# One order per operation in a four-layer graph network: own lags, own banks, a row factor, a repeated column, two exponentials and a masked minimum

## What was changed

- Each operation of each engine has its own lag (the step in which it works on pair 0) in `LAGS`, from 0 to 4 on TensorE and VectorE and up to 6 and 7 on ScalarE and for the store. The order of the operations on each engine and the banks of the 33 products are new. Most of the waits that an operation's place in the order implies are left out.
- a: the row term leaves the scores on TensorE. VectorE makes it as a product with a repeated row, summed over the features (`aR`), ScalarE takes its exponential (`aE`), and VectorE multiplies it into the row sum and the reciprocal (`aH1`).
- k: TensorE takes the column of `ks`, repeated 128 times, against the identity in place of `ones` against a diagonal matrix. The leaky relu and its exponential become two exponentials on ScalarE, of z and 0.2 z, and their maximum on VectorE. The division by the row sum (`kNm`) and the last normalization (`yN`) are on ScalarE.
- h: q is scaled by -1/8 when it is copied; a masked minimum is the bias of the exponential, and the four negations of a step are gone.
- m: the low part of x is made by GpSimd.

```diff
-STAGE = {"m": 0, "a": 1, "h": 2, "k": 3}
+LAGS = {
...
+    "tensor": {0: """mW1 mW0 mA1 mA0""",
+        1: """aXT aG aV aS aPV0 aPV1""",
+        2: """x2T k0 q1 k1 q0""",
+        3: """S1 S0 v1 v0 T10 T11 T00 PV1 T01 PV0""",
+        4: """out1 out0 kXT y20 y21 ksj y010 y011 kT Ty0 Ty1 TT0 TT1"""},
...
+        def program(engine, name, step, setup=None):
+            prologue = DEPTH[name] + 1
+            for t in range(prologue):
+                step(t)
...
+            with engine.Fori(prologue, pairs) as t:
+                step(t)
+            for t in range(pairs, pairs + DEPTH[name]):
+                step(t)
...
-                    for c in range(C):
-                        product3(b[:, 0:G * N], part(Wrow, every, c), part(xT["a"], every, c), c == 0, False, True)
...
-                        mm = pe.matmul(bank_of("k_sj")[:, g * N:(g + 1) * N], ones[:], diag[:, g], start=True, stop=True)
+                        mm = pe.matmul(bank_of("ksj")[:, g * N:(g + 1) * N], ks[:, g, 1:2].broadcast_to([128, 128]), ident[:], start=True, stop=True)
...
+                if on("aE"):
+                    act.activation(aer[:], ar[:], ACT.Exp, bias=cq_col[:, 0:1])
...
-                    act.activation(kz[:], kl[:], ACT.Exp).then_inc(S["k_e"], 1)
+                        act.activation(kl[:, g], bank_of("ksj")[:, g * N:(g + 1) * N], ACT.Exp, bias=ks[:, g, 0:1])
+                        last = act.activation(kl5[:, g], bank_of("ksj")[:, g * N:(g + 1) * N], ACT.Exp, bias=ks5[:, g:g + 1], scale=SLOPE)
...
+                        last = act.activation(kt[:, g], kw[:, g], ACT.Copy, scale=krden[:, g:g + 1])
...
+                        last = act.activation(y[:, g], hh["k"][:, g], ACT.Identity, bias=shift["k"][:, g:g + 1], scale=rstd["k"][:, g:g + 1])
...
-                        last = dve.tensor_scalar(diag[:, g], ident[:], ks[:, g, 1:2], None, ALU.mult)
...
-                        dve.tensor_scalar(kt[:, g], kw[:, g], krden[:, g:g + 1], None, ALU.mult).then_inc(S["k_tr"], 1)
...
-                    dve.scalar_tensor_tensor(out=kl[:], in0=kw[:], scalar=SLOPE, in1=kw[:], op0=ALU.mult, op1=ALU.max).then_inc(S["k_leaky"], 1)
+                    dve.tensor_tensor(kz[:], kl[:], kl5[:], ALU.max).then_inc(S["kE"], 1)
...
-                    dve.tensor_scalar(hnmx[:, g, heads], hmx[:, g, heads], -(DH ** -0.5), None, ALU.mult).then_inc(S["h_nmx"], 1)
...
+                        last = dve.tensor_tensor_reduce(hs[:, 1, h], bank_of("Se1")[:, m * N:(m + 1) * N], mpos[:, 1],
+                                                        1.0, BIG, ALU.add, ALU.min, hmn[:, 1, h:h + 1])
...
+                        last = dve.tensor_tensor(aden[:, g:g + 1], bank_of(f"aPV{g}")[:, D:D + 1], aer[:, g:g + 1], ALU.mult)
...
+                        last = dve.tensor_tensor_reduce(aprod[:, g], x1[:, g], wrow_bc[:], 1.0, 0.0, ALU.mult, ALU.add, ar[:, g:g + 1])
```

More of the change, by code:

```diff
@@ L54 @@
 SLOPE = 0.2
-STAGE = {"m": 0, "a": 1, "h": 2, "k": 3}
-PRODUCTS = [
[5 rows of a table removed]
+LAGS = {
+    "sync": {0: """Lx0T LadjT0 Lx0""",
+        1: """LadjT1""",
+        2: """Ladj2""",
+        3: """Lmask""",
[7 rows of a table added]
+    "scalar": {0: """mAhi mXhi""",
+        1: """mE1 mE0""",
+        2: """aXhi aXf aE aGT aVhi aEx aPhi ex""",
+        3: """hXhi ek0 eq1 ek1""",
+        4: """eq0 E10 E11 ev1 E00 ev0 E01 eT10 eT11 eT00 eT01 ohi1 ohi0""",
+        5: """kXhi kyhi0 kyhi1 kz kNm kThi k1hi0 k1hi1""",
+        6: """yN"""},
+    "vector": {0: """mL1 mL0 mH1 mH2 mN aR""",
+        1: """aXlo aVlo aH1 aH2""",
+        2: """aN hXlo""",
+        3: """x10 x00 x11 x01 M10 M11 M00 M01 olo1 olo0""",
+        4: """hH1 hH2 hN kXlo ks kylo1 kE kW kylo0 kTlo k1lo0 k1lo1 kH1 kH2"""},
+    "gpsimd": {0: """mXlo mAlo""",
+        1: """mR x1b aP aPlo""",
+        2: """aRs""",
+        3: """exs gM x2b mix""",
+        4: """hRs""",
+        5: """kRs"""},
+}
@@ L77 @@
[L77 to L100, removed]
+CLAIMED = {
[7 rows of a table added]
+}
@@ L155, in build @@
         rstd = {s: sb("rstd_" + s, G) for s in "mahk"}
+        shift = {s: sb("shift_" + s, G) for s in "mahk"}
         xT = {s: parts("xT_" + s, C, G * N) for s in "mahk"}
@@ L207, in build, with bank_of @@
         mcolg = maskT.rearrange("n (p g) -> p n g", g=G)
-        bank_A, bank_rows, bank_cols = [bank[b] for b in range(8) if b not in (BANK["m_xW0"], BANK["m_xW1"])][:3]
+        bank_A, bank_rows, bank_cols = (bank[b] for b in (0, 1, 3))
         every = slice(None)
+        def bank_of(product):
+            return bank[BANK[product]]
         def as_f32(t):
@@ L274, in _, with setup @@
[L274 to L284, removed]
+            def setup():
+                load_weight("in_m", wm_in, wm)
+                load_weight("in_p", wq_in, wq)
+                load_weight("in_p", wk_in, wk)
+                load("in_p", vec_in[:], columns)
+                load_weight("in_q", wkv_in, wkvT)
+                load("in_q", kab_col[:], kab.unsqueeze(0).broadcast_to([128, 1]))
+                load_weight("in_a", wv_in, wvT)
+                load_row("in_a", bv_bc[:], bv.unsqueeze(0))
+                load("in_h", wqkv_in, wqkv.rearrange("(c p) (i n) -> p c i n", p=128, i=3))
+                load_weight("in_h", wo_in, wout)
+                load_row("in_h", bout_bc[:], bout.unsqueeze(0))
+                for k in range(HOPS):
+                    load_weight("in_k", wk3_in[:, k], wk3[k])
+                    load_row("in_k", bk3_in[:, k], bk3[k:k + 1, :])
@@ L285, in step, with n, pair, on @@
+            def step(t):
+                def n(op):
+                    return t - LAG[op] + 1
+                def pair(op):
+                    return t - LAG[op]
+                def on(op):
+                    return active(op, t)
+                def later(op):
+                    return not isinstance(t, int) or t > LAG[op]
+                if on("Lx0T"):
+                    if later("Lx0T"):
+                        sp.wait_ge(S["mXlo"], n("Lx0T") - 1)
                     gate()
-                    load_mask(p + 1)
@@ L301, in step @@
+                if on("Ladj3"):
+                    if later("Ladj3"):
+                        sp.wait_ge(S["kW"], n("Ladj3") - 1)
                     gate()
[L302 to L305, removed]
+                    sp.dma_start(adj3[:].rearrange("p g n -> p (g n)"), adj[pair("Ladj3")]).then_inc(S["Ladj3"], 16)
+                if on("Ladj2"):
+                    if later("Ladj2"):
+                        sp.wait_ge(S["exs"], n("Ladj2") - 1)
@@ L317, in step @@
[L317 to L329, removed]
@@ L330, in _ @@
-            sp.wait_ge(S["y_out"], 16 * pairs)
+                    sp.dma_start(x0[:], xg[pair("Lx0")]).then_inc(S["Lx0"], 16)
+            program(sp, "sync", step, setup)
+            sp.wait_ge(S["Sy"], 16 * pairs)
         loads = {"m": 1, "p": 3, "q": 2, "a": 2, "h": 3, "k": 2 * HOPS}
@@ L416, in step @@
-                if "k" in stages:
-                    inv_std("k", made("k"))
-                if "m" in stages:
-                    inv_std("m", made("m"))
-            step(0, stages_at(0))
-            pool.wait_ge(S["in_a"], 16 * loads["a"])
-            step(1, stages_at(1))
-            pool.wait_ge(S["in_h"], 16 * loads["h"])
-            step(2, stages_at(2))
-            step(3, stages_at(3))
-            with pool.Fori(4, pairs) as t:
-                step(t, "mahk")
-            for t in range(pairs, steps):
-                step(t, stages_at(t))
+                    pool.tensor_scalar(mpos[:], m2[:], -BIG, BIG, ALU.mult, ALU.add).then_inc(S["gM"], 1)
@@ L433, in _ @@
+                if on("aPlo"):
+                    pool.wait_ge(S["aPhi"], n("aPlo"))
+                    pool.tensor_tensor(aP[1][:], ap[:], as_f32(aP[0][:]), ALU.subtract).then_inc(S["aPlo"], 1)
+            program(pool, "gpsimd", step)
         @block.tensor
@@ L439, in product3, with part @@
                 return pe.matmul(o, lhs[1], rhs[0], start=False, stop=last, skip_group_check=skip)
+            def part(pair, *index):
+                return tuple(q[index] for q in pair)
             def products_A():
+                pe.wait_ge(S["ident"], 3)
                 pe.wait_ge(S["in_p"], 16 * loads["p"])
@@ new lines, in weights @@
+                def weights(op, s):
+                    if first(op):
+                        pe.wait_ge(S["weights_lo"], WEIGHTS[s])
+                if on("aXT"):
+                    weights("aXT", "a")
+                    pe.wait_ge(S["mN"], n("aXT"))
+                    transposes("aXT", x1).then_inc(S["aXT"], 1)
+                if on("out1"):
+                    claim("out")
+                    heads_out(1)
+                if on("out0"):
+                    pe.wait_ge(S["olo0"], n("out0"))
+                    heads_out(0).then_inc(S["out0"], 1)
@@ L664, in step @@
+                    mm.then_inc(S["aV"], 1)
+                if on("mA1"):
+                    if first("mA1"):
```

(172 more changed lines are left out.)

1236 lines of the change are left out of this document (515 added, 721 removed), and 17 rows, old and new, of tables (CLAIMED, LAGS, PRODUCTS).

## The program it belongs to

```python
x = _layernorm(x + _L0(x, adj))     # "m": relu([x, adj @ x / max(deg, eps)] @ W.T)
x = _layernorm(x + _L1(x, adj))     # "a"
x = _layernorm(x + _L2(x, mask, adj, adj))   # "h"
x = _layernorm(x + _L3(x, adj))     # "k"

# L1, one head, no scale, no maximum subtracted
weight = adj * jnp.exp(query @ keyt.T)          # query = x Wq + bq, keyt = x Wk + bk
weight = weight / jnp.sum(weight, axis=2, keepdims=True)
return weight @ value
# L2, 8 heads of 64
dots = jnp.where(m2, q @ k.T * scale, -big)
attn = softmax(dots) * LA + LG * where(m2, adj, 0) + LD * exp(-where(m2, dist, big))
out = (attn @ v) @ W_out + b_out
# L3, 3 hops
e = leaky_relu(sj[:, None, :] + si[:, :, None] + ab[0], negative_slope=0.2)
alpha_matrix = A * jnp.exp(e)
transition = alpha_matrix / (jnp.sum(alpha_matrix, axis=-1, keepdims=True) + 1e-12)
for k in range(3):
    H = H + Xk @ Wk[k] + bk[k]
    Xk = transition @ Xk
return relu(H)
```

## The kernel as it stood

| | |
|---|---|
| time, median of 3 runs | 1217.22 us (1216.81 to 1217.42) |
| the profiled execution | 1215.52 us, its span 1213.6 us |
| TensorE matmul busy | 1122.4 us, 92% |
| VectorE busy | 1074.1 us, 89% |
| ScalarE busy | 686.7 us, 57% |
| GpSimd busy | 425.0 us, 35% |
| chain that ended last | PE 58%, DVE 31%, issue 7% |

### Its profile

How to read it: one execution, slowest core, us unless ns; L and a number is a source line. 1 busy time by engine, 2 the same in 40 slices (tenths; PEclk the granted TensorE clock), 3 DMA queues, 4 the chain that set the end, 5 groups by cost and what they waited for, 6 DMA issues and landing times.

```text
span 1213.6 us, 30771 instructions
## 1 busy us (share of the span) xinstructions
PE 1122.4 (92%) x9012; PEld 1019.1 (84%) x9012; DVE 1074.1 (89%) x4018; ACT 686.7 (57%) x2126; POOL 425.0 (35%) x648
## 2 busy tenths in 40 slices
PE   5799999999999999999999999999999999999884
PEld 5688888888888888988888888888888888898874
DVE  5589999999999999999999999999999999999975
ACT  4456565656566555566555656565556655556651
POOL 2332244343234434234434323433323443422420
PEclk8899999999999999999999999999999999999997
DMA  7111011111011111111101101111101111100000
GB/s 235 32 33 32 28 44 44 36 40 31 26 44 44 43 32 37 29 36 44 44 31 44 31 27 44 44 36 40 31 27 43 44 44 31 38 28 23 19 15 18
DMA packets 53672, 48.43 MB, mean 40 GB/s; under 512 B 13328, under 2 KB 49040, under 8 KB 53648
## 3 DMA queue, kind: packets, MB, share of 16 engines
q1 hardware_dynamic: 53648, 48.14, 13.4%
HBM read 39.73 MB, written 8.39 MB: 40 GB/s over the span
## 4 chain that ended last, share of the span: by engine, by line
PE 58%; DVE 31%; issue 7%; SPq 1%; ACT 1%; DVEq 1%; DMA 1%; POOL 0%; POOLq 0%; ACTq 0%
PE bank L437 14%; PE bank L438 14%; PE bank L439 14%; DVE work L1055 9%; DVE work L1069 5%; PE bank L562 5%; PE bank L548 5%; DVE ktr L1155 4%; PE bank L499 3%; PE bank L531 3%; DVE diag L1105 2%; DVE av_lo L1148 2%; DVE kw L1139 1%; DVE kw L1119 1%; PE bank L684 1%
## 5 line engine op out<-in xcount | busy, mean ns | idle before, releaser
L742 ACT ACTIVATE work<-bank 128x512 f32<-128x512 f32 x320 | 177.3, 603 | 160.8 <-PE bank L439 158.6
L787 ACT ACTIVATE work<-work,hnmx 128x128 f32<-128x128 f32 x512 | 198.7, 393 | 96.9 <-DVE hnmx L1060 96.9
L1069 DVE SCALAR_TENSOR_TENSOR work<-work,hr,mix 128x128 f32<-128x128 f32 x512 | 162.7, 380 | 4.5
L437 PE MATMUL bank<-xT_h_hi,Wqkv_hi 128*128 128x256 f32 x512 | 143.9, 281 | 0.9 <-DVE xT_h_lo L1216 0.9
L438 PE MATMUL bank<-xT_h_lo,Wqkv_hi 128*128 128x256 f32 x512 | 143.6, 280 | 0.0
L439 PE MATMUL bank<-xT_h_hi,Wqkv_lo 128*128 128x256 f32 x512 | 143.5, 280 | 0.0
L1055 DVE CUSTOM_DVE_ANT_0 work<-bank,mneg 128x128 f32<-128x128 f32 x512 | 117.4, 285 | 3.1
L404 POOL TENSOR_TENSOR ap<-ae,adj1T 128x256 f32<-128x256 f32 x32 | 23.6, 738 | 236.7 <-ACT ae L887 236.7
L787 ACT ACTIVATION_READ_ACCUMULATOR work<-work,hnmx 128x1 f32 x512 | 98.3, 192 | 0.0
L437 PEld LDWEIGHTS bank<-xT_h_hi,Wqkv_hi 128*128 128x128 f32 x512 | 96.7, 189 | 1.4 <-DVE xT_h_lo L1216 0.9
L438 PEld LDWEIGHTS bank<-xT_h_lo,Wqkv_hi 128*128 128x128 f32 x512 | 96.7, 189 | 0.0
(11 more groups left out here) (192 smaller groups left out, 3695.1 us busy)
## 6 DMA issues: line engine op xcount, KB each, us to landing
x0T<-in_x_T SPq DMA_DIRECT2D x32, 256.0 KB, 2.8
x<-in_x SPq DMA_DIRECT2D x32, 256.0 KB, 2.7
adj<-in_adj_rows SPq DMA_DIRECT2D x64, 128.0 KB, 2.1
out<-y SPq DMA_DIRECT2D x32, 256.0 KB, 2.2
adj0T<-in_adj_T SPq DMA_DIRECT2D x32, 128.0 KB, 2.3
adj1T<-in_adj_T SPq DMA_DIRECT2D x32, 128.0 KB, 2.1
work<-in_L_gnn_W_qkv SPq DMA_DIRECT2D x1, 1536.0 KB, 8.9
mrow<-in_nodemask SPq DMA_DIRECT2D x32, 32.0 KB, 2.6
```

What stands on the lines that cost most here:

```text
L437: pe.matmul(o, lhs[0], rhs[0], start=first, stop=False, skip_group_check=skip)
L742: return act.activation(dst, src, ACT.Copy)
L787: act.activation(hs[:, g, h], hs[:, g, h], ACT.Exp, bias=hnmx[:, g, h:h + 1], scale=DH ** -0.5, accum_out=hden[:, g, h:h + 1]).then_inc(S[ ...
L1069: last = dve.scalar_tensor_tensor(out=hs[:, g, h], in0=hs[:, g, h], scalar=hr[:, g, h:h + 1], in1=mix[:, g], op0=ALU.mult, op1=ALU.add)
```

## Expected

TensorE was taken to bound the kernel, its step falling from 36.00 to 33.67 us. The sum was 1217 - 75 + 10 (new waits) + 7 (fill and drain) = 1159 us, stated as 1158, between 1138 and 1188.

## On the chip

Faster: a run takes 5.1% less time than it did.

The changed kernel takes 1155.47 us (median of 4 runs, 1152.72 to 1156.98), against 1217.01 us before (1215.75 to 1217.42). The ratio is 0.9493, 95% interval 0.9474 to 0.9513: 61.5 us, or 5.1%, faster.

A forecast was written before the change was run, and what follows sets the result against it.

The forecast's parts named there:

- three of its terms: Over the whole kernel: 75 us saved over 32 pairs, 10 us of new waits, 7 us of longer fill and drain.
- the six row-term products: On TensorE's path: these products go, and they take 0.70 us a step.
- TensorE's product for the column term, which was to cost the same: On TensorE: the column product keeps its shape and should cost the same.
- The two waits: On TensorE: the 1.19 us diagonal wait disappears; the 0.44 us wait for the normalized transition is hidden by other products.
- VectorE comes well under TensorE's step, at 28 us, ScalarE to 24, GpSimd to 15: Other engines' work a step: VectorE falls from 33.1 to 28 us, ScalarE ends near 24, GpSimd near 15.
- 0.3 us a step of new waits, 10 us: On TensorE: its denser schedule meets short chains through ScalarE and VectorE, 0.3 us a step, 10 us in all.
- 7 us for a longer fill and drain: At both ends: the pipeline, one step deeper on TensorE and more on ScalarE, lengthens fill and drain; 7 us allowed.
- The way to the other side, a loop through three engines that doesn't fit in a step: Three-engine cycle exceeds 33.7 us; TensorE waits 2.8 us a step; with longer fill and drain about 1240 us; slower 0.04.

## Review

### Why the prediction was right

The kernel went from 1217.0 to 1155.5 us, where 1158 was forecast between 1138 and 1188. The main cause is that TensorE, which set the step, lost both work and all of its waits: its busy time in a stretch of 500 us in the middle went from 477.23 to 500.00 us, and a step from 36.01 to 33.27 us. The mechanism was right. That the sum came so close is luck: three of its terms were off, by -13, -10 and +21 us, and nearly cancel.

- **TensorE sets the step, and the six row-term products are worth 0.70 us of it: right.** With these products put back on TensorE alone, the step grew by 0.72 us and the kernel took 1174.6 us, though VectorE and ScalarE had fewer operations. TensorE's product for the column term, which was to cost the same, takes 0.37 us from start to start in place of 0.44.
- **The two waits disappear: right, and their price was too low.** The gaps in the trace, 1.19 us for the diagonal and 0.44 us for the normalized transition, were summed with the row term to 2.33 us a step or 75 us. The step lost 2.74 us, 87.7 us in all; 0.72 of it is the row term, which leaves 2.0 us where the gaps show 1.63. A gap begins at the modelled end of a matmul, while the next could start before that. Measured from start to start, sixteen score products took 2.35 us ahead of the wait for the diagonal and 1.09 us elsewhere, and one product took 0.84 us ahead of the wait for the transition and 0.23 elsewhere. So the two waits cost 1.26 and 0.61 us, together 1.87 of the 2.0 us; 0.07 more is the column product.
- **VectorE comes well under TensorE's step, at 28 us, ScalarE to 24, GpSimd to 15: right in size.** They measured 431.41, 351.75 and 204.59 us of 500, which is 28.7, 23.4 and 13.6 us a step. That VectorE would hold the step if nothing left it was right too. With the diagonal taken out alone, VectorE was still full: the kernel took 1195.9 us, and the step lost only 0.66 of the 1.26 us, 0.38 of the rest being a longer wait for the transition. With the new order and the old work (but the low part of x on GpSimd) the kernel took 1223.2 us, no faster than before.
- **0.3 us a step of new waits, 10 us: wrong.** TensorE's list of waits in the middle 500 us is empty; this term measured 0.
- **7 us for a longer fill and drain: wrong by a factor of four.** What lies outside of 32 steps grew from 61 to 89 us. It arises in the fill: the first pair reaches the last stage at 120.2 us in place of 85.0 (some of these 35 us come back later), TensorE is busy 28.2 of the first 60 us in place of 39.8, and its granted clock there is 0.76 in place of 0.87. From 50 to 60 us it is 0.50, after 3.8 us of work in the 10 us ahead; the kernel before has 0.51 from 20 to 30 us. In the drain it waits about as long as before (15.6 us listed in the last 154 us, against 17.4 in the last 124). Every kernel with the new order has the late first pair, whatever its work, and none with the old. Moving the preparation of the weights out of the first pair's way left the time at 1155.7 us. So the order with its lags is the cause, and the deeper lags are the likely part of it, with one step of 33 us more ahead of the last stage on TensorE; no run changed the lags alone, and what the lower clock costs was not taken apart. The Trainium skill, TensorE: Matmul & The Clock Gate, Part 1, has an idle array at 1.2 GHz and a busy one at 2.4 GHz; the stretches at 0.50 and 1.00 agree.
- **The way to the other side, a loop through three engines that doesn't fit in a step: it didn't close in the changed kernel, but one of this kind exists.** With all replacements in the old order, ScalarE waited 5.5 us a step for GpSimd's share of the last normalization, the next pair's copy queued behind it, TensorE waited 1.4 us there, and the kernel took 1244.0 us.

So the gain is the sum of a gain and a loss, in the profiled executions 87.7 us from the steps less 27.7 outside of them. The replacements without the two moves to ScalarE (the division by the row sum and the last normalization) bring 1.34 us a step and 41.5 us in all in the old order. The new order with the old work brings 0.86 us a step, 28 us in the steps, and costs 34 outside. Of the kernels that were run, only the one with both has no waits of TensorE left, and the last normalization on ScalarE, which waited 5.5 us a step in the old order, waits for nothing in the middle of the new one. How much of the 2.0 us each would keep under another placement of single operations stays open: in both mixed kernels some places were chosen by hand.

### What to carry to other kernels

When a pipeline is limited by one engine and its neighbour is nearly as full, price a removed wait only together with the load of the engine that caused it; here half of it did not arrive. Price the wait itself from start to start, not by the listed gap. Count the fill by following the first item through the new order: here it took 28 us out of 88. An operation that waits for a helper belongs where the helper's result has arrived: the last normalization waited 5.5 us for GpSimd at the end of its own step, 1.1 us at the head of VectorE's next one, and not at all in the middle of the changed kernel.

### What the runs showed of the hardware

One VectorE operation has several prices, depending on what GpSimd does meanwhile. The division by the row sum in the kernel before, least, median and most in ns:

```profile
L1155 DVE TENSOR_SCALAR ktr<-kw,krden x64: 281/664/1326, 99.2 to 1202.3; 128x128 f32<-128x128 f32 x64
```

one such pair near the end, where GpSimd has nothing to do from 1191.5 to 1209.1 us, and one beside GpSimd:

```profile
1202.15 0.49 DVE L1155 TENSOR_SCALAR ktr<-kw,krden 128x128 f32<-128x128 f32 x2
...
603.41 1.84 DVE L1155 TENSOR_SCALAR ktr<-kw,krden 128x128 f32<-128x128 f32 x2
603.88 1.29 POOL L411 TENSOR_TENSOR x2b<-x,bout_bc 128x512 f32<-128x512 f32 x1
```

The second runs from 603.41 to 605.25 us, and GpSimd's operation ends at 605.17. The Trainium skill, SBUF — State Buffer, Who interferes with whom, says that VectorE's tensor_scalar in a two-port mode and a GpSimd operation exclude each other for a whole instruction, and that ScalarE waits for no one. The trace agrees: the pair took 0.49 us alone and 1.84 us beside GpSimd, and on ScalarE the same division took 387 to 437 ns in all 64 cases. The listed durations overlap, so the exclusion itself isn't seen, only its price. The move to ScalarE bought a steady price: more than VectorE's 281 ns alone, but less than half of the 958 ns that it took on average in the middle of the kernel before.
